# Splitting each 1024-column recurrence scan of a state-space layer into two dependent halves

### What does this kernel compute?

```python
    dt = softplus(dt_low @ W_dt + b_dt)
    A = -jnp.exp(A_log)
    dA = jnp.exp(jnp.einsum('bld,dn->bldn', dt, A))
    dB = jnp.einsum('bld,bln->bldn', dt, Bm)
    def step(h, e):
        a_t, b_t, u_t, c_t = e
        h = a_t * h + b_t * u_t[..., None]      # the scan, over 1024 tokens
        y_t = jnp.einsum('bdn,bn->bd', h, c_t)
        return (h, y_t)
...
    # first expert layer: 8 experts, all computed, weighted by cw
    for e in range(E):
        h = x @ W1[e] + b1[e]
        a, g = jnp.split(h, 2, axis=-1)
        out = out + cw[:, e:e + 1] * ((a * silu(g)) @ W2[e] + b2[e])
```

### What was edited?

Each scan runs as two instructions, over columns 0 to 511 and 512 to 1023. The second takes its start value from column 511 of the first's output, and VectorE waits for that on a new semaphore. `HALF` is 512. `scan_done` is raised by the second.

```diff
+        half_scanned = sem("half_scanned")
...
                 dve.wait_ge(hT_ready, ((i * E + e) * 2 + m // 2 + 1) * QH)
-                V.tensor_tensor_scan(hs[:, m, :], dA[:, m, :], bx[:, m, :], 0.0, ALU.mult, ALU.add)\
-                    .then_inc(scan_done, 1)
+                V.tensor_tensor_scan(hs[:, m, 0:HALF], dA[:, m, 0:HALF], bx[:, m, 0:HALF], 0.0, ALU.mult, ALU.add)\
+                    .then_inc(half_scanned, 1)
+                dve.wait_ge(half_scanned, (i * E + e) * SCANS + m + 1)
+                V.tensor_tensor_scan(hs[:, m, HALF:T], dA[:, m, HALF:T], bx[:, m, HALF:T], hs[:, m, HALF - 1:HALF],
+                                     ALU.mult, ALU.add).then_inc(scan_done, 1)
```

### What did one profiled run look like?

How to read it: one execution, slowest core, us unless ns; L and a number is a source line. 1 busy time by engine, 2 the same in 40 slices (tenths; PEclk the granted TensorE clock), 3 DMA queues, 4 the chain that set the end, 5 groups by cost and what they waited for, 6 DMA issues and landing times.

```text
span 1302.6 us, 17070 instructions
## 1 busy us (share of the span) xinstructions
PE 945.6 (73%) x4876; PEld 717.8 (55%) x4876; DVE 1002.9 (77%) x2033; ACT 572.0 (44%) x670; POOL 729.5 (56%) x406
## 2 busy tenths in 40 slices
PE   2634445678989868888888586888887779995436
PEld 1223335346767753666776444677766457783326
DVE  3289998539999997699999994999999934447411
ACT  1532220366565614755655246565661342232332
POOL 3099992039998503599983031999882341111324
PEclk9655556769999977799999876899998679997569
DMA  3211110023131100231220003132213121100011
GB/s 127 66 55 59 62 51 1 0 83 93 54 96 54 42 1 3 81 97 52 93 85 12 1 0 99 49 97 64 80 40 110 37 68 38 32 16 0 23 52 53
DMA packets 49510, 69.18 MB, mean 53 GB/s; under 512 B 4893, under 2 KB 35086, under 8 KB 49328
## 3 DMA queue, kind: packets, MB, share of 16 engines
q1 hardware_dynamic: 47264, 64.44, 16.7%
q0 software_dynamic: 2192, 4.10, 0.9%
HBM read 62.07 MB, written 9.75 MB: 55 GB/s over the span
## 4 chain that ended last, share of the span: by engine, by line
PE 39%; DVE 31%; issue 13%; POOL 6%; ACT 3%; DVEq 2%; DMA 1%; ACTq 0%; POOLq 0%
PE pm L972 12%; DVE acc L1330 8%; PE pz L1003 7%; PE pw L987 7%; DVE big L1314 5%; POOL big L497 5%; DVE x L1358 2%; PE pw L799 2%; DVE act_s L1344 2%; PE pw L810 1%; PE pz L827 1%; ACT sg L744 1%; PE pm L799 1%; PE pm L946 1%; DVE chan L1131 1%
## 5 line engine op out<-in xcount | busy, mean ns | idle before, releaser
L497 POOL TENSOR_TENSOR big<-chan,b_rep 128x512 f32<-128x512 f32 x256 | 516.4, 2053 | 158.0 <-DVE chan L1144 88.7
L1314 DVE TENSOR_TENSOR_SCAN big<-big 128x1024 f32<-128x1024 f32 x128 | 332.9, 2601 | 16.5 <-POOL big L497 9.6
L1003 PE MATMUL pz<-consts_s,big 128*128 128x128 f32 x1024 | 183.2, 322 | 153.2 <-DVE big L1314 86.5
L1003 PEld LDWEIGHTS pz<-consts_s,big 128*128 128x128 f32 x1024 | 137.8, 163 | 202.8 <-DVE acc L1330 86.8
L1330 DVE SCALAR_TENSOR_TENSOR acc<-pz,c_tok,acc 128x256 f32<-128x256 f32 x512 | 213.7, 467 | 7.2 <-PE pz L1003 7.0
L744 ACT ACTIVATE sg<-pm,b_s 112x512 f32<-112x512 f32 x192 | 127.9, 687 | 196.0 <-PE pm L972 195.2
L972 PE MATMUL pm<-x_hi,w_lo 128*112 128x512 f32 x384 | 172.7, 450 | 31.9 <-DVE act_s L1344 17.9
L987 PE MATMUL pw<-w_s,act_s 112*128 112x128 f32 x1536 | 182.0, 275 | 2.0 <-DVE act_s L1344 2.0
L987 PEld LDWEIGHTS pw<-w_s,act_s 112*128 112x128 f32 x1536 | 179.2, 192 | 6.3 <-issue 2.6
L734 ACT ACTIVATE big<-chan,neg_a 128x1024 f32<-128x1024 f32 x128 | 141.6, 1143 | 93.4 <-DVE big L1314 91.7
L1344 DVE SCALAR_TENSOR_TENSOR act_s<-pm,b_s,sg 112x512 f32<-112x512 f32 x192 | 138.3, 739 | 50.6 <-ACT sg L744 50.6
(11 more groups left out here) (228 smaller groups left out, 1115.3 us busy)
## 6 DMA issues: line engine op xcount, KB each, us to landing
b_rep<-bT_scratch SPq DMA_DIRECT2D x64, 512.0 KB, 5.5
w_s<-in_w SPq DMA_DIRECT2D x33, 336.0 KB, 3.2
w_s<-in_w SPq DMA_DIRECT2D x32, 168.0 KB, 3.2
dispatch_scratch<-big POOLq DMA_DIRECT2D x1, 2064.0 KB, 9.2
big<-dispatch_scratch SPq DMA_DIRECT2D x8, 258.0 KB, 3.1
xt<-in_x SPq DMA_DIRECT2D x4, 512.0 KB, 6.1
x<-in_x SPq DMA_DIRECT2D x4, 512.0 KB, 4.9
out_y<-rows SPq DMA_DIRECT2D x4, 512.0 KB, 3.4
```

What stands on the lines that cost most here:

```text
L497: last = nc.gpsimd.tensor_tensor(bx[:, 2 * nn + h, b * HALF:(b + 1) * HALF], dtu[:, h, b * HALF:(b + 1) * HALF], b_rep[:, slot, b * HALF:( ...
L1003: last = nc.tensor.transpose(pz[:, q % 2, tt * DI + h * P:tt * DI + (h + 1) * P], hs[:, 2 * nn + h, (2 * q + tt) * P:(2 * q + tt + 1) * P] ...
L1314: V.tensor_tensor_scan(hs[:, m, :], dA[:, m, :], bx[:, m, :], 0.0, ALU.mult, ALU.add)\
```

### How fast was the old version?

| | us |
|---|---|
| median of 3 runs (lowest, highest) | 1301.3 (1299.5, 1302.23) |
| the profiled execution | 1305.36, its span 1302.6 |
| busy in the span: PE (TensorE) | 945.6 (73%) |
| DVE (VectorE) | 1002.9 (77%) |
| ACT (ScalarE) | 572.0 (44%) |
| POOL (GpSimd) | 729.5 (56%) |

### What was predicted before the run?

The prediction took VectorE as the bound where the change acts. It added 17 us for batches 1 to 3 and 4 us for the first batch's loop, together 21 us, giving 1322 us, range 1312 to 1334.

### What happened to the run time?

Run time went up by 5.4%.

With the scans in halves the kernel takes 1372.4 us (1368.2 to 1373.5) against 1301.8 us: ratio 1.0539, 95% interval 1.0511 to 1.0566. That is 70.7 us more, over three times the 21 us forecast and outside the range. The two profiled executions, 1305.36 and 1368.17 us, lie closer together than the medians; their spans are 1302.6 and 1366.1 us.

What follows compares the result with a forecast made beforehand.

Steps and rivals of the forecast that it cites:

- VectorE is the bound, so nearly all that is added counts.: Loops with scans and experts, 96 of 128 scans: VectorE busy 100.00 of 100.00 us, so 17 us wholly on the path.
- The first batch's loop: Loop without expert layer, VectorE busy 108.20 of 120 us: 32 x 0.18 = 6 us added, 4 counted.
- Nobody gets data earlier.: Engines waiting for scans: TensorE, ScalarE and GpSimd still wait for the whole scan; no gain counted.
- The fixed part is paid twice, 0.18 us a scan.: Each of 128 scans: a second fixed part of 0.14 to 0.15 us plus 0.03 to 0.04 for the dependent start.
- a way to a larger number: Second half: start value read from memory, or the wait's register work, costs VectorE another 0.05 us a scan (+6 us).
- the wait for GpSimd was taken as unchanged: Scans beside GpSimd: mean 2601 ns against 2.27 us undisturbed, 0.33 us each; only its easing was named, as giving less.
- The one way to the other side: Break between halves lets GpSimd's multiplies through: 42 us relief against 23 us added, near 1282 us; faster given 0.05.

### Why was the prediction wrong: the price of the second instruction was roughly there, the doubled wait for GpSimd was not?

The main cause of the measured loss: a scan, which reads two operands from SBUF, and a GpSimd instruction that reads SBUF hardly overlap; whoever is second waits for the end of the other, and with two instructions VectorE can be second twice in a scan. Of the 70.7 us (1301.8 to 1372.4), 29.2 are the second instruction itself and about 41 are that waiting. The first number is the difference between whole and half scans when GpSimd's products `bx` are turned into fills, which only write, and its weight split (each expert's weights, read from SBUF and cut into a high and a low part) is reduced to 8 of 672 columns (1250.6 and 1279.8 us). The second is the rest; in the traces the scans' waiting grew from 42 to 87 us, by 45.

Point by point:

- **"VectorE is the bound, so nearly all that is added counts."** Right, nearly. In the traces the scans' busy time on VectorE grew from 332.9 to 406.2 us, by 73.3 us, and the stretch from the first scan to the last from 917.2 to 983.5 us, by 66. In the loops with scans and experts VectorE was full before (100.00 of 100.00 us) and after (99.39), and a turn grew from 22.0 to 24.15 us. The first batch's loop, where the forecast counted 4 of 6 us, grew in full: a turn went from 17.8 to 20.4 us, and its four scans from 11.2 to 13.8.
- **"Nobody gets data earlier."** Right: TensorE, ScalarE and GpSimd still wait for the second half.
- **"The fixed part is paid twice, 0.18 us a scan."** Too small. An undisturbed pair takes 1.21 + 0.03 + 1.28 = 2.52 us against 2.27, so 0.25 us: 0.15 of fixed part (2 x 1.21 - 2.27), 0.03 of pause and 0.07 for the start value, as a second half that starts from a constant takes 1.20 to 1.22 us. The first two are the forecast's; that a scan's fixed part is 0.15 us did not follow from its rows, which had no scan of another width, but the half scans bear it out. The third it named as a way to a larger number, at 0.05 us, and left out of the sum. In total it is 128 x 0.25 = 32 us by the trace and 29.2 us by the runs, against 21 forecast.
- **The step that failed: the wait for GpSimd was taken as unchanged, or as something that the break could only ease.** Every scan was known to take 2601 ns in the mean against 2.27 us undisturbed; that surplus, 332.9 - 128 x 2.27 = 42 us, was put into the sum as unchanged. But it is paid at the start of an instruction that finds GpSimd reading, and there are now twice as many starts. After the change the surplus is 406.2 - 128 x (1.21 + 1.28) = 87 us, twice as much: 38 us in 69 delayed first halves, 49 us in 72 delayed second halves, where 42 us lay in 87 delayed whole scans. The trace before held the sign of it: a product that met a running scan took 3.27 us, where an undisturbed one takes 1.27, so it sat until the scan was over; a product that sits there is the next to go at any break. The one way to the other side that the forecast named priced the break as 42 us of relief; by the traces it brought about 45 us of waiting.
- **What of the break lets GpSimd in.** The pause for the semaphore is not needed. With two halves that have no tie at all, the second issued 0.07 us before the first had ended, disturbed second halves still took 2.2 us and the kernel 1362.1 us, 4.5% above before and 10 us under the changed kernel. The boundary between two instructions is enough.
- **What GpSimd gained was worth nothing.** The forecast's way to the other side had an equal gain on the products. That half came true, and more: they fell from 2053 to 1525 ns in the mean, 516.4 to 383.9 us in all, as a product now sits through half a scan at most. But VectorE was the bound, and GpSimd then waited 194.4 us for second halves, since the buffers that it writes come free when a scan is done.

The Trainium skill, SBUF — State Buffer, section "Who interferes with whom", says that a VectorE instruction with two SBUF inputs contends with a GpSimd instruction that reads SBUF, not with one that only writes it. The same page's section "Summary: rules for kernel authors" in the Trainium skill says that of such a pair the second to issue is blocked until the first is through. The traces agree: scans beside products took up to 3.30 us, scans beside fills 2.28 us in the mean; the fills took 0.52 to 0.54 us whether they met a scan or not; and in the kernel with fills and whole scans the weight split's low part took 3.67 us when it was issued during a scan and 1.6 us when it met none.

Who made the scans wait can be read from the changed kernel's trace, by the GpSimd instruction that was running when a delayed half was issued: 77 of the 87 us lie behind products and 10 us behind the weight split (in the kernel before 41 of 42 us behind products). So of the 45 us added some 36 are the products' and some 9 the split's. What each would cost without the other is not settled: with the products as fills the weight split alone still held up second halves by 25 us, but GpSimd's rhythm was another there.

### What carries over to other kernels?

If VectorE is the bound and GpSimd reads SBUF beside it, count VectorE's starts of two-SBUF-input instructions, not their columns: each start can wait for one GpSimd instruction, so one long instruction was better than two short ones here (42 against 87 us of waiting). Look for the wait inside the durations (largest and median against smallest, and both engines' timelines side by side); the idle columns show nothing of it. Price a cut with the other engine running, and test it with that engine's reads taken away.

### What did the runs show of the hardware?

- The waiting of scans and products for each other goes by whole instructions: a half scan of 1.21 us took 1.75 us behind a product that had 0.67 us to go, and the product behind that half 2.19 us instead of 1.27.
- Two scans issued back to back, the second 0.07 us before the first's end, still let a waiting GpSimd instruction in between.
- A scan's start value read from SBUF cost 0.07 us (1.28 against 1.21 us for 512 columns), and leaving it out of the changed kernel gave no measurable time (1373.2 against 1372.4 us), because second halves that wait for a product end when the product lets them. The 56 undisturbed ones saved some 3 us together, less than the scatter of the runs (1368.8 to 1376.1).
- GpSimd's cast of 128x672 is drawn in too: 0.74 us undisturbed, 1.68 us when issued during a half scan.
- VectorE's sums into `acc`, with one operand in PSUM, took no longer beside GpSimd: 467 ns in the mean beside the products, 475 beside the fills.
